# Two attention phases: the attention output moves from the scores' banks to the back ring, and attend follows the next pair's scores

**Profile.** The page is one execution under the profiler, slowest core; times in us unless marked ns, Lnnn a source line. Parts: engine busy times, 40 slices in busy tenths (PEclk is TensorE's granted clock), DMA queues, the critical chain, the costliest instruction groups (busy, mean ns, idle before and its releaser), DMA issues. The chain is left out here.

```text
span 3113.7 us, 81063 instructions
## 1 busy us (share of the span) xinstructions
PE 3036.8 (98%) x27200; PEld 2789.0 (90%) x27200; DVE 2421.8 (78%) x5046; ACT 1649.2 (53%) x5686; POOL 1070.1 (34%) x1097
## 2 busy tenths in 40 slices
PE   8999999988999999999999999999999979999998
PEld 7999999978999999999988999999999879999997
DVE  7888888876778877887777777777777758778776
ACT  6888888873333333333333333333333348888887
POOL 3333333323434344434443222222221224444433
PEclk9999999999999999999999999999999989999999
DMA  4111111102111111011102111111111111111110
GB/s 150 44 42 47 43 45 42 42 31 85 39 40 33 36 39 40 29 40 39 40 30 80 51 51 45 42 48 51 51 51 51 36 45 48 52 54 52 48 53 33
DMA packets 145230, 149.21 MB, mean 48 GB/s; under 512 B 9744, under 2 KB 142736, under 8 KB 145168
## 3 DMA queue, kind: packets, MB, share of 16 engines
q1 hardware_dynamic: 145168, 148.42, 15.2%
HBM read 98.05 MB, written 50.33 MB: 48 GB/s over the span
## 5 line engine op out<-in xcount | busy, mean ns | idle before, releaser
L854 ACT ACTIVATE l_probs<-l_s,l_s_shift 128x128 f32<-128x128 f32 x1536 | 595.6, 400 | 12.8 <-DVE l_s_shift L1009 12.7
L854 ACT ACTIVATION_READ_ACCUMULATOR l_probs<-l_s,l_s_shift 128x1 f32 x1536 | 305.4, 199 | 0.0
L861 ACT ACTIVATE l_probsT<-l_back 128x512 f32<-128x512 f32 x384 | 216.9, 599 | 146.8 <-PE l_back L696 146.7
L111 PE MATMUL second_ring<-graph_weight_hi,second_hT_hi 128*128 128x384 f32 x768 | 282.5, 368 | 0.3 <-DVE second_hT_lo L1629 0.3
L1000 DVE TENSOR_TENSOR l_s<-l_SO,l_bias 128x1536 f32<-128x1536 f32 x128 | 224.6, 1755 | 60.9 <-PE l_SO L687 42.8
L111 PE MATMUL first_ring<-graph_weight_hi,first_hT_hi 128*128 128x384 f32 x768 | 267.1, 348 | 0.5 <-DVE first_hr L1684 0.5
L113 PE MATMUL first_ring<-graph_weight_hi,first_hT_lo 128*128 128x384 f32 x768 | 258.5, 337 | 0.0
L113 PE MATMUL second_ring<-graph_weight_hi,second_hT_lo 128*128 128x384 f32 x768 | 258.2, 336 | 0.0
L112 PE MATMUL first_ring<-graph_weight_lo,first_hT_hi 128*128 128x384 f32 x768 | 258.1, 336 | 0.0
L112 PE MATMUL second_ring<-graph_weight_lo,second_hT_hi 128*128 128x384 f32 x768 | 257.8, 336 | 0.0
L1826 POOL TENSOR_SCALAR second_t<-second_t 128x768 f32<-128x768 f32 x63 | 174.9, 2776 | 237.5 <-DVE second_t L1776 237.5
(11 more groups left out here) (222 smaller groups left out, 9481.4 us busy)
## 6 DMA issues: line engine op xcount, KB each, us to landing
x_mid<-x SPq DMA_DIRECT2D x96, 384.0 KB, 2.5
x<-x_mid SPq DMA_DIRECT2D x96, 384.0 KB, 3.2
x<-in_x SPq DMA_DIRECT2D x32, 384.0 KB, 3.2
out<-x SPq DMA_DIRECT2D x32, 384.0 KB, 2.5
l_adj<-in_adj SPq DMA_DIRECT2D x64, 128.0 KB, 2.9
first_adj<-in_adj SPq DMA_DIRECT2D x64, 128.0 KB, 2.4
second_adj<-in_adj SPq DMA_DIRECT2D x64, 128.0 KB, 2.1
first_adjT<-in_adjT SPq DMA_DIRECT2D x32, 128.0 KB, 2.4
```

What stands on the lines that cost most here:

```text
L111: nc.tensor.matmul(out, lh, rh, start=c == 0, stop=False)
L854: ins = nc.scalar.activation(probs[:, g, r, c, :], s[:, g, r, c, :], ACT.Exp, bias=s_shift[:, g, r, c:c + 1], accum_out=s_sum[:, g, c, r:r ...
L861: nc.scalar.activation(probsT[:, g, c].rearrange("p r k -> p (r k)"), back[slot][:, :], ACT.Copy).then_inc(back_free[slot].sem, 1)
```

**Starting point.**

| what | value |
|---|---|
| median of 3 runs | 3115.03 us (3110.97 to 3116.23) |
| profiled execution | 3115.52 us, span 3113.7 us |
| TensorE matmuls, busy | 3036.8 us (98%) |
| VectorE, ScalarE, GpSimd, busy | 2421.8 us (78%), 1649.2 us (53%), 1070.1 us (34%) |
| first attention, 60 to 700 us: TensorE, VectorE, ScalarE | 628.67, 540.45, 520.23 us busy of 640, granted clock 0.99 |
| last attention, 2680 to 3080 us: TensorE, VectorE, ScalarE | 397.86, 316.25, 332.75 us busy of 400, granted clock 1.00 |

**Computes.**

```python
def _L0_gnn_ref(x, spatial_encoding, edge_encoding, Wq, Wk, Wv, bv, Wo, bo):
    q = (x @ Wq.T).reshape(b, n, NUM_HEADS, HEAD)
    k = (x @ Wk.T).reshape(b, n, NUM_HEADS, HEAD)
    v = (x @ Wv.T + bv).reshape(b, n, NUM_HEADS, HEAD)
    bias = (spatial_encoding + edge_encoding)[:, None]
    scores = jnp.einsum('bqhd,bkhd->bhqk', q, k) * scale + bias
    row_nonzero = jnp.any(scores != 0, axis=-1, keepdims=True)
    scores = jnp.where(row_nonzero, scores, -jnp.inf)
    p = jnp.nan_to_num(jax.nn.softmax(scores, axis=-1))
    out = jnp.einsum('bhqk,bkhd->bqhd', p, v).reshape(b, n, h)
    return out @ Wo.T + bo
...
def _L3_gnn_ref(input_graph, adj, Wq, bq, Wk, bk, Wv, bv, beta):
    q = _split_heads(input_graph @ Wq + bq)
    k = _split_heads(input_graph @ Wk + bk)
    v = _split_heads(input_graph @ Wv + bv)
    scores = jnp.einsum('bhqd,bhkd->bhqk', q, k) / jnp.sqrt(jnp.asarray(HD, input_graph.dtype))
    scores = scores + beta * adj_e
    scores = jnp.where(adj_e > 0, scores, jnp.asarray(-9000000000000000.0, scores.dtype))
    out = jnp.einsum('bhqk,bhkd->bhqd', jax.nn.softmax(scores, axis=-1), v)
    return out.transpose(0, 2, 1, 3).reshape(...)
...
h = jnp.maximum(_layernorm(x, axis=-1), 0.0)
x = x + _L0_gnn_ref(h, adj, adj, ...)   # and so on for the layers 1, 2 and 3
```

**Change tried.**

`O` gets two places of the back ring's order per pair (place 0 for the first graph; for the second graph the one behind its transposes), and the signals of its own go: it is announced and freed by the ring's. Attend stands directly behind the next pair's scores in TensorE's stream. VectorE takes the last result ahead of the scores, takes the first `O` directly behind the scores, and in the last phase takes the second `O` ahead of the keys' copies. Left out of the diff below are the removed signals' declarations.

```diff
@@ -508,13 +508,12 @@
         SO = ctx.enter_context(nc.psum_tensor(f"{tag}_SO", [P, R, BANK], F32))
         S = SO[:, :, 0:C * P].rearrange("p r (c k) -> p r c k", c=C)
-        O = SO[:, 0:C, C * P:C * P + P]
         back = [ctx.enter_context(nc.psum_tensor(f"{tag}_back{j}", [P, BANK], F32)) for j in range(2)]
         front = [ctx.enter_context(nc.psum_tensor(f"{tag}_front{j}", [P, BANK], F32)) for j in range(2)]
         sig = core.signals
         FI = 4
-        BI = 5 if is_first else 4
+        BI = 6 if is_first else 5
@@ -525,7 +524,8 @@
         PARTS = C + 1 if is_first else C
-        SECOND_T, FIRST_OUT, FIRST_T, SECOND_OUT = 0, PARTS, PARTS + 1, PARTS + 1 + C
+        O_PLACE = (0, 1 + PARTS)
+        SECOND_T, FIRST_OUT, FIRST_T, SECOND_OUT = 1, PARTS + 2, PARTS + 3, PARTS + 3 + C
         FIRST_F = SECOND_OUT + 1
         BEFORE = (1, 3) if is_first else (2, 1)
@@ -571,6 +569,11 @@
             bias_step = sig("bias_step", 2)
             bqk_set = core.signals.once("bqk_set", 1)
+        def o_wait_taken(engine, k, g):
+
+            slot, n = spot(k, O_PLACE[g])
+            engine.wait_ge(back_free[slot].sem, back_free[slot].base + n + 1)
+
         def wait_in(engine, signals, k, parity):
             engine.wait_ge(signals[parity].sem, dma_at(signals[parity], k, parity))
@@ -679,7 +682,6 @@
                 pe.wait_ge(front_free[1].sem, at(front_free[1], k, 3))
                 pe.wait_ge(s_taken.sem, at(s_taken, k, g))
-                pe.wait_ge(o_taken.sem, at(o_taken, k - 1, g))
                 t = slice(g * P, (g + 1) * P)
                 for c in range(C):
                     for r in range(R):
@@ -705,24 +707,24 @@
                                               factor[:, g, c].rearrange("p r e -> p (r e)"), core.ident[:, :])
                 ins.then_inc(back_full[place[0]].sem, 1)
-            def attend(k, parity, g, last_place, taken):
+            def attend(k, parity, g, last_place):
                 n = FRONT_V[g]
                 pe.wait_ge(front_free[n % 2].sem, at(front_free[n % 2], k, n // 2 + 1))
-                pe.wait_ge(s_taken.sem, taken)
-                pe.wait_ge(o_taken.sem, at(o_taken, k, g))
-
+                place = spot(k, O_PLACE[g])
                 for slot, n in last_place:
-                    pe.wait_ge(back_free[slot].sem, back_free[slot].base + n + 1)
+                    if slot != place[0]:
+                        pe.wait_ge(back_free[slot].sem, back_free[slot].base + n + 1)
+                O = take_back(place)[:, 0:C * P].rearrange("p (c k) -> p c k", c=C)
                 for c in range(C):
                     for r in range(R):
                         ins = nc.tensor.matmul(O[r * HD:(r + 1) * HD, c, :], v[:, parity, g, c * R + r, :],
                                                probsT[:, g, c, r, :], start=True, stop=True)
-                ins.then_inc(o_full.sem, 1)
+                ins.then_inc(back_full[place[0]].sem, 1)
             def transpose_o(k, g, place):
-                pe.wait_ge(o_taken.sem, at(o_taken, k, g + 1))
+                o_wait_taken(pe, k, g)
                 slot = take_back(place)
                 for c in range(C):
                     ins = nc.tensor.transpose(slot[:, c * P:(c + 1) * P], oT_f[:, g, c, :], core.ident[:, :])
@@ -776,10 +778,9 @@
                 if nxt:
                     scores(k + 1, 1 - parity, 0)
+                attend(k, parity, 0, FT[C - 2:C])
                 if ahead:
                     project(k + 2, 0, 0)
-                attend(k, parity, 0, FT[C - 2:C], at(s_taken, k + 1, 1) if nxt else at(s_taken, k + 1, 0))
-                if ahead:
                     project(k + 2, 0, 1)
                 transpose_probs(k, 1, 0, ST[0])
                 transpose_probs(k, 1, 1, ST[1])
@@ -790,11 +791,10 @@
                     transpose_factors(k, 1, ST[C])
                 if nxt:
                     scores(k + 1, 1 - parity, 1)
+                attend(k, parity, 1, ST[C - 2:C])
                 result(k, 0, spot(k, FIRST_OUT))
                 if ahead:
                     project(k + 2, 1, 0)
-                attend(k, parity, 1, ST[C - 2:C], at(s_taken, k + 2, 0) if nxt else at(s_taken, k + 1, 0))
-                if ahead:
                     project(k + 2, 1, 1)
                     values(k + 2, 1)
                 if nxt:
@@ -868,7 +868,7 @@
                                      ACT.Copy).then_inc(back_free[slot].sem, 1)
             def high_o(k, g):
-                act.wait_ge(o_taken.sem, at(o_taken, k, g + 1))
+                o_wait_taken(act, k, g)
                 nc.scalar.activation(oT.hi[:, g], oT_f[:, g], ACT.Copy).then_inc(oT_hi_ready.sem, 1)
             if is_first:
@@ -1047,18 +1047,20 @@
                         in0=s_abs[:, g, :, :, None].to_broadcast([P, C, R, HD]),
                         scalar=0.0, in1=rsum[:, g, :, :, None].to_broadcast([P, C, R, HD]), op0=ALU.not_equal, op1=ALU.mult).then_inc(factor_ready.sem, 1)
-            def take_o(k, g, place):
-
+            def take_o(k, g, factors):
+
+                slot, n = spot(k, O_PLACE[g])
+                O = back[slot][:, 0:C * P].rearrange("p (c k) -> p c k", c=C)
                 if is_first:
-                    slot, n = place
-                    dve.wait_ge(back_free[slot].sem, back_free[slot].base + n + 1)
+                    f_slot, f_n = factors
+                    dve.wait_ge(back_free[f_slot].sem, back_free[f_slot].base + f_n + 1)
                     dve.wait_ge(oT_lo_ready.sem, at(oT_lo_ready, k - 1, g + 1))
-                    dve.wait_ge(o_full.sem, at(o_full, k, g + 1))
-                    nc.vector.tensor_tensor(oT_f[:, g], O, factorT[:, g], ALU.mult).then_inc(o_taken.sem, 1)
+                    dve.wait_ge(back_full[slot].sem, back_full[slot].base + n + 1)
+                    nc.vector.tensor_tensor(oT_f[:, g], O, factorT[:, g], ALU.mult).then_inc(back_free[slot].sem, 1)
                 else:
-                    dve.wait_ge(o_full.sem, at(o_full, k, g + 1))
-                    nc.vector.tensor_copy(oT_f[:, g], O).then_inc(o_taken.sem, 1)
+                    dve.wait_ge(back_full[slot].sem, back_full[slot].base + n + 1)
+                    nc.vector.tensor_copy(oT_f[:, g], O).then_inc(back_free[slot].sem, 1)
             def take_result(k, g, place):
@@ -1111,28 +1113,25 @@
             abs_scores(0, 1)
             def first_graph(k, parity, ahead, h, nxt, first, before):
+                if not first:
+                    take_result(k - 1, 1, spot(k - 1, SECOND_OUT))
                 if nxt:
                     take_scores(k + 1, 1 - parity, 0)
-                if not first:
-                    take_result(k - 1, 1, spot(k - 1, SECOND_OUT))
-                if h and is_first:
+                take_o(k, 0, before)
+                if h:
                     norm.dve_moments(dve, k + 3, 1 - parity)
                 if is_first:
                     invert_sums(k, 1)
-                    take_o(k, 0, before)
                     spread_factors(k, 1)
                     if nxt:
                         abs_scores(k + 1, 0)
                         shift_scores(k + 1, 0)
                 else:
-                    if h:
-                        norm.dve_moments(dve, k + 3, 1 - parity)
                     if nxt:
                         max_scores(k + 1, 0)
                     invert_sums(k, 1)
                     if nxt:
                         negate_max(k + 1, 0)
-                    take_o(k, 0, before)
                 if ahead:
                     take_values(k + 2, parity, 0)
@@ -1155,6 +1154,7 @@
                         negate_max(k + 1, 1)
                         abs_scores(k + 1, 1)
                 else:
+                    take_o(k, 1, place)
                     if ahead:
                         copy_k(k + 2, parity, 0)
                     if nxt:
@@ -1162,7 +1162,6 @@
                     take_result(k, 0, spot(k, FIRST_OUT))
                     if ahead:
                         copy_k(k + 2, parity, 1)
-                    take_o(k, 1, place)
                     if ahead:
                         take_values(k + 2, parity, 1)
                     if nxt:
```

More of the change, by code:

```diff
@@ L558, in attention_phase @@
         probs_ready = sig("probs_ready", G * C)
-        o_full = sig("o_full", G)
-        o_taken = sig("o_taken", G)
         rsum_ready = sig("rsum_ready", G)
```

**Forecast.** The prediction took TensorE to bound both attention phases. From 3115 us it took 13 us for shape switches, added 16 us for the last phase's wait and 3 us for the first's: 3121 us, range 3102 to 3136 us.

**Effect.** Run time stayed within half a per cent, down by 0.22%.

The kernel now takes 3106.71 us (median of 13 runs, 3104.65 to 3108.0) against 3114.79 us before on the same chip (13 runs, 3110.97 to 3116.23): a ratio of 0.9978, 95% interval 0.997 to 0.9985. It is 8.1 us, or a quarter of a per cent, faster; the forecast was 3121 us, slower. The profiled execution took 3104.65 us, against 3115.52 us of the profiled one before.

The account below looks back on a forecast made before the run.

Parts of the forecast that it names:

- The saving per graph: TensorE, both attention phases: attend directly behind the scores saves 0.1 us of shape switches per graph, about 13 us over 128 graphs.
- the three switches: TensorE's matmul shape changes: one way out and one way in go, one between tiled shapes comes; about 0.1 us each.
- strongest way to the other side: Scores-to-attend switch costs nothing, saving 0.2 us per graph (26 us); keys' copy wait half as long (8 us); about 3100 us.
- The wait in the last phase: VectorE's 0.55 us copy of O delays the keys' copy; values about 0.5 us late in each of 32 pairs: 16 us.
- The wait in the first phase: First graph's attend waits for the last result to leave its ring slot, perhaps 0.1 us: 3 us over 32 pairs.

**Why the prediction was wrong.**

The kernel got 8.1 us faster (3106.71 us against 3114.79 us) where 3121 us, slower, was forecast, with a range of 3102 to 3136 us. The main cause: with attend next to the scores, two switches of matmul shape per graph (out of the scores' tiled shape into the full 128x128 one, and from that into attend's) give way to one, between the two tiled shapes. That is worth 0.19 us per graph, about twice what was forecast, on the engine that bounds both attention phases. With the second graph's attend moved behind the first graph's result, away from the scores but inside no projection, a pair of the first phase took 0.20 us more (20.72 instead of 20.51 us) and the kernel 3116.36 us, of which 4.7 us came back at the end of that phase.

- **The saving per graph was sized at 0.1 us; it is 0.19 us.** The forecast put each of the three switches at 0.1 us, so that two go and one comes. The step that failed is the price of the way out of a tiled shape into the full one: it is 0.21 us. The forecast read it from one gap, between the first two full passes (0.22 us instead of 0.12 us), and left out the pause ahead of the first of them: the next stage starts 0.22 us behind the scores' last four passes, where such fours follow each other by 0.11 us, and a projection likewise behind attend's. The two other switches are near the 0.1 us put: 0.11 us from the full shape into attend's, 0.13 us from the scores' into attend's. So 0.21 + 0.11 - 0.13 = 0.19 us are saved, and queries and keys together take 6.57 us per pair instead of 6.94 us in the first phase. At 0.19 us for each of 128 graphs it is about 24 us, where 13 us were forecast.
- **The forecast's strongest way to the other side had 0.2 us per graph, by luck.** It took the switch between the two tiled shapes to cost nothing. That switch shows the same 0.11 us ahead of attend's first pass as the one into the full shape shows ahead of a projection's; the number came out because the way into the full shape costs twice what was put. The Trainium skill's page "TensorEngine Tiling (Array Packing)", under "Key Properties", says that changing the tiling mode drains TensorE. The trace agrees: at each change of shape here, that between 32x128 and 128x32 too, the first pass comes about 0.1 us late, while from the keys to the values, both of the full shape, it kept the step of 0.12 us before the change.
- **The end of the first phase was not in the sum.** The last attend now runs ahead of the last but one output projection, which covers the way of its O through VectorE, ScalarE and GpSimd. The stretch from the last full pair's scores to the graph layers fell from 56.7 to 52.0 us, and went back to 56.7 us with attend behind the result. 4.7 us, once. About 2.5 us of it is TensorE's clock: eight steps of each of the last two output projections took 2.7 us at a granted clock of 0.50 before, and take 1.5 us at 1.00 now.
- **The wait in the last phase came as forecast.** VectorE's copy of O in front of the keys' copy was to hold the values' product back by 0.5 us per pair, 16 us in all. The product started 0.63 us behind the last keys' matmul instead of 0.12 us. With the copy of O put back behind the keys alone, a pair of that phase went from 18.01 to 17.54 us and the kernel from 3106.71 to 3093.97 us: 12.7 us, somewhat less than the 16 us. This part of the change makes the kernel slower.
- **The wait in the first phase came as forecast too**: the first graph's attend waits 0.11 us per pair for the last result's slot (0.1 us was forecast), about 4 us in all.

With the measured sizes: 24 us saved by the switches and 4.7 us at the end of the first phase; 4 us lost in the first phase. In the last phase a pair is 0.22 us longer though the switches save 0.38 us, so its waits are 0.60 us, 19 us over 32 pairs; 0.51 us of that is the values' wait for the keys' copy. That makes 5.7 us faster, against 8.1 us measured and 7.5 us by the two stretches of the profiles (the first phase 12.4 us shorter, the last 4.9 us longer). The rest is of the size by which the untouched graph layers differ from one profile to another (1.1 to 3.4 us shorter than before, with less time at the lower clock) and is not explained further.

The moves of banks and order can't be taken apart at will: with O in the ring and both engines in the old order the kernel took 3192.93 us, since transposes then waited 55.5 us, over 32 pairs, for VectorE to come to O. VectorE's early take of the second graph's O in the last phase is the part that costs. Its early take of the first graph's O is what should make the ring usable: with only the second one late the waits did not come back, but the first was not tried alone.

**What to carry to other kernels.**

Put matmuls of tiled shapes next to each other in TensorE's stream, since the way back into the full shape was the dearest switch here (0.21 us); price a switch by the pause ahead of the first pass behind it as well as by the gap behind that pass, and put a range on a switch that has no row. When a result moves into a ring, its reader must come to it before the slot's next writer does, and what that reader does earlier pushes back what stood there: look for a consumer that had no slack. A sum over the steady pairs leaves out the drain at the end of a phase, where order decides which chain stays uncovered.

**What the runs showed of the hardware.**

Every change of matmul shape shows a pause, also the one between two tiled shapes. Behind the last four passes of the scores (32x128) the next stage starts after 0.22 us, be it of the full shape or of attend's (128x32), where such fours follow each other by 0.11 us. In the full shape another 0.1 us follows behind the first pass (0.28 instead of 0.18 us, or 0.22 instead of 0.12 us), behind attend's first four passes 0.02 us. So the way from a tiled shape into the full one costs 0.21 us, the one from the full shape into attend's 0.11 us, into the scores' 0.19 us (0.09 us ahead of them and 0.10 us behind their first four), and the one from 32x128 to 128x32 0.13 us, all by the starts of the passes over the steady pairs.

And where the first phase drains, the lower clock stands behind the waits. Over the last 12.0 us ahead of the graph layers TensorE's mean granted clock was 0.73 before the change (689.5 to 701.5 us) and 1.00 after it (677.1 to 689.1 us). Before, it was 0.50, the lower of the two levels (1.2 GHz), from 695.9 to 699.2 us, right behind the 2.49 us wait; after, it fell to 0.50 at the graph layers' start (689.1 to 695.9 us), behind a wait of 2.28 us. Part of the 4.7 us is matmuls at the lower level, such as those of the projection that start 0.32 us apart (690.00 to 690.32 us) instead of 0.18 us (682.64 to 682.82 us).
